# A Mamba2 and mixture-of-experts layer on eight cores: the stage ahead of the first decays laid out anew

**Profiler page.** How to read it: one execution, slowest core, us unless ns; L and a number is a source line. 1 busy time by engine, 2 the same in 40 slices (tenths; PEclk the granted TensorE clock), 3 DMA queues, 4 the chain that set the end, 5 groups by cost and what they waited for, 6 DMA issues and landing times.

```text
span 151.1 us, 2572 instructions; the slowest of 8 cores (147.0 to 151.1 us)
## 1 busy us (share of the span) xinstructions
PE 139.9 (93%) x717; PEld 114.7 (76%) x717; DVE 120.5 (80%) x278; ACT 97.6 (65%) x203; POOL 90.3 (60%) x128
## 2 busy tenths in 40 slices
PE   6749998999999798899999999999999999999991
PEld 4524785877989687788888888888888888888880
DVE  3570297775955849984899999999999999999962
ACT  0363977417736887446898686777877777767530
POOL 2468026354757660007665899977897778974250
PEclk9995999999999999999988889999999999999999
DMA  3584603030153343000410442513331200000002
GB/s 73 119 293 185 253 0 107 4 106 2 37 176 104 104 109 99 4 0 5 137 69 0 118 112 88 138 70 104 104 103 22 90 0 0 0 2 0 7 0 69
DMA packets 5726, 11.38 MB, mean 75 GB/s; under 512 B 1040, under 2 KB 2192, under 8 KB 5712
## 3 DMA queue, kind: packets, MB, share of 16 engines
q1 hardware_dynamic: 4976, 10.89, 24.1%
q10 hardware_dynamic: 736, 0.33, 0.9%
HBM read 10.95 MB, written 0.26 MB: 74 GB/s over the span
## 4 chain that ended last, share of the span: by engine, by line
PE 76%; DVE 10%; DMA 4%; ACT 4%; POOL 2%; ACTq 1%; issue 1%; DVEq 0%
PE bank L941 19%; PE bank L942 18%; PE bank L943 18%; PE bank L951 4%; DMA arena<-in_rows 4%; PE bank L952 3%; DVE arena L701 2%; PE bank L929 2%; PE bank L966 2%; PE bank L1012 1%; PE bank L978 1%; PE bank L1014 1%; ACT L524 1%; ACT L446 1%; PE bank L1013 1%
## 5 line engine op out<-in xcount | busy, mean ns | idle before, releaser
L358 POOL TENSOR_TENSOR w_lo<-w_stage,w_hi 128x384 fp32r<-128x384 f32 x46 | 46.2, 1014 | 36.3 <-ACT w_hi L431 36.3
L941 PE MATMUL bank<-x_hi,w_hi 128*128 128x512 f32 (+1 forms) x116 | 41.8, 360 | 1.4 <-DVE arena L701 1.4
L942 PE MATMUL bank<-x_hi,w_lo 128*128 128x512 f32 (+1 forms) x116 | 40.6, 350 | 0.0
L943 PE MATMUL bank<-x_lo,w_hi 128*128 128x512 f32 (+1 forms) x116 | 40.5, 349 | 0.0
L565 ACT ACTIVATE h_hi<-arena 128x512 fp32r<-128x512 f32 x46 | 28.9, 632 | 12.6 <-PE bank L943 12.5
L402 POOL TENSOR_TENSOR h_lo<-arena,h_hi 128x208 fp32r<-128x208 f32 x46 | 31.5, 696 | 7.6 <-ACT h_hi L565 7.5
L873 DVE TENSOR_TENSOR h_lo<-arena,h_hi 128x304 fp32r<-128x304 f32 x46 | 29.1, 656 | 0.3 <-ACT h_hi L565 0.3
L894 DVE TENSOR_TENSOR arena<-arena,bank 128x512 f32<-128x512 f32 x44 | 28.7, 675 | 0.0
L941 PEld LDWEIGHTS bank<-x_hi,w_hi 128*128 128x128 f32 x116 | 22.2, 192 | 5.2 <-DVE arena L701 2.0
L829 DVE TENSOR_TENSOR arena<-bank,arena 128x512 f32<-128x512 f32 x34 | 23.1, 680 | 2.4 <-PE bank L943 2.4
L560 ACT ACTIVATE arena<-bank 128x512 f32<-128x512 f32 x34 | 20.2, 594 | 6.5 <-PE bank L943 6.4
(11 more groups left out here) (154 smaller groups left out, 172.0 us busy)
## 6 DMA issues: line engine op xcount, KB each, us to landing
w_stage<-in_wall SPq DMA_DIRECT2D x23, 384.0 KB, 3.3
arena<-in_wc SPq DMA_DIRECT2D x3, 256.0 KB, 6.5
arena<-in_wc SPq DMA_DIRECT2D x1, 384.0 KB, 7.5
arena<-in_x SPq DMA_DIRECT2D x2, 64.0 KB, 2.4
arena<-in_x ACTq DMA_DIRECT2D x2, 64.0 KB, 2.8
arena<-in_wc SPq DMA_DIRECT2D x1, 128.0 KB, 5.5
arena<-in_mo SPq DMA_DIRECT2D x1, 128.0 KB, 7.4
out<-arena SPq DMA_DIRECT2D x1, 128.0 KB, 1.7
```

The costliest lines, as they stand in the source:

```text
L358: pool.tensor_tensor(w_lo[:, at], staged(i), w_hi[:, at].bitcast(F32), ALU.subtract).then_inc(wlo_ready, 1)
L941: pe.matmul(o, wk[0], hi, start=first, stop=False)
L942: pe.matmul(o, wk[1], hi, start=False, stop=False)
L943: return pe.matmul(o, wk[0], lo, start=False, stop=final)
```

**Timings so far.**

- time, median of 3 runs: 152.87 us (151.82 to 153.08)
- the profiled execution's own time: 152.95 us
- its span, slowest of 8 cores: 151.1 us (147.0 to 151.1)
- busy: TensorE, VectorE, ScalarE, GpSimd: 93%, 80%, 65%, 60%
- chain that ended last, by engine: TensorE 76%, VectorE 10%, DMA 4%, ScalarE 4%
- 12 warm-up matmuls of TensorE: 1.49 to 6.13 us
- projections of one unit (L951, L952, 8 records): 1.72 us on the chain
- its gate (L966), the product of the output weights (L1049): 0.63 us, 0.48 us
- fill matmuls (two L909 records after the scores): 0.46 us on the chain

**Computes.**

```python
x = x + mamba_both_ways(layernorm(x))        # x: 16 x 256 x 128, float32
x = x + experts(layernorm(x))

# one direction on 64 of the 128 channels; the second on the flipped sequence
z, xBC, dt = split(rmsnorm(u) @ in_w.T)      # 128, 128 + 128 + 128, 2 heads
x, B, C = silu(conv_b + conv4(xBC))          # 4 taps, causal
dt = softplus(dt + dt_bias)
h_t = exp(-dt * exp(A_log)) * h + (dt * x) B_t;   y = h_t C_t + D * x
y = rmsnorm(y * silu(z)) @ outp_w.T          # then both directions @ op_w.T + op_b

# experts: 64 routed (8 chosen of 4 groups) and 2 shared ones, hidden size 88
out = sum_e w_e(t) * (silu(x @ Wg.T) * (x @ Wu.T)) @ Wd.T
```

**Modification.**

- The first transfers: each sequence's tokens come in one transfer, one on each of two queues; the identity is made on GpSimd, and not loaded; four weight transfers move between the queues.
- Bias and A arrive as one row on one partition; ScalarE repeats them along that row, two matmuls with one row turn them into columns, and GpSimd takes e to the power of A_log. ScalarE's table load for that exp falls away.
- Step sizes and gates use the half of the array that holds the direction. Heads of the directions lie 64 partitions apart, so decays have 128 partitions instead of 64.
- The sums of squares, their factors and the output product are done per direction; in the order of work the product of the output weights, the gates, `spread(3)`, `experts_low(0)` and `mask(2)` come earlier; the second fill goes away.

```diff
-        dt_ps = bank[1][:, 0:JT * U * NHD].rearrange("p (j n) -> p j n", j=JT)
+        dtT_ps, decT_ps = bank[6][:, 0:L], bank[6][:, L:2 * L]
+        dt_ps = bank[1][:, 0:L].rearrange("p (j n) -> p j n", j=JT)
+        few_ps = bank[3][:, 0:2]
...
-            sp.dma_start(xt[:, 0, :], x_v[:, 0, :]).then_inc(x_in[0], 16)
+            sp.dma_start(xt[:, 0:JT, :], x_v[:, 0:JT, :]).then_inc(x_in[0], 16)
             sp.dma_start(cols, cols_d).then_inc(cols_in, 16)
-            sp.dma_start(xt[:, JT, :], x_v[:, JT, :]).then_inc(x_in[1], 16)
             sp.dma_start(wc[:, 0, 0:4 * P], wc_d[:, 0, 0:4 * P]).then_inc(inw_in[0], 16)
-            sp.dma_start(wc[:, 0, 4 * P:6 * P], wc_d[:, 0, 4 * P:6 * P]).then_inc(tap0_in, 16)
             sp.dma_start(wc[:, 0, 6 * P:10 * P], wc_d[:, 0, 6 * P:10 * P]).then_inc(taps_in[0], 16)
-            sp.dma_start(wc[:, 1, 0:4 * P], wc_d[:, 1, 0:4 * P]).then_inc(inw_in[1], 16)
             sp.dma_start(wc[:, 1, 4 * P:10 * P], wc_d[:, 1, 4 * P:10 * P]).then_inc(taps_in[1], 16)
-            sp.dma_start(mo_sb[0:HALF, :, :], mo_d).then_inc(mo_in, 16)
             sp.dma_start(gwt, gwt_d).then_inc(gwt_in, 16)
...
             pool.memset(ones, 1.0).then_inc(init_done, 1)
             for s in range(S):
                 pool.memset(stack[s][0][:, 0:3], 0.0).then_inc(pads_ready, 1)
                 pool.memset(stack[s][1][:, L - 1:L + 2], 0.0).then_inc(pads_ready, 1)
+            pool.memset(scan_eye, 1.0).then_inc(eye_ready, 1)
+            pool.memset(w_dt, 0.0).then_inc(wdt_ready, 1)
+            pool.memset(euler, math.e).then_inc(init_done, 1)
+            pool.memset(minus, -1.0).then_inc(init_done, 1)
+            pool.wait_ge(eye_ready, 1)
+            pool.affine_select(ident, ident, [[-1, P]], ALU.is_equal, 0.0, base=0, channel_multiplier=1).then_inc(eye_ready, 1)
             pool.memset(scan_eye[:, P:L], 0.0).then_inc(eye_ready, 1)
-            pool.memset(w_dt, 0.0).then_inc(wdt_ready, 1)
-            pool.wait_ge(init_done, 3)
+            pool.wait_ge(init_done, 4)
+            pool.wait_ge(eye_ready, 3)
+            pool.tensor_copy(scan_eye[:, L:LB], ident).then_inc(eye_ready, 1)
...
+                if s == 0:
+                    pool.wait_ge(wdt_ready, 1)
+                    pool.wait_ge(cols_in, 16)
+                    pool.tensor_tensor(w_dt[:, NHD:W_DT].rearrange("p (r q) -> p r q", r=2)[:, :, 0:NHD], bc(cols[:, WDT:WDT + NHD], 1, 2),
+                                       bc(cols[:, WDT + NHD:WDT + 2 * NHD], 1, 2), ALU.add).then_inc(wdt_ready, 1)
...
-            pool.wait_ge(wdt_ready, 1)
-            pool.wait_ge(cols_in, 16)
-            for r in (U, PICK + U):
-                at = w_dt[:, r:r + D * (W_DT + NHD)].rearrange("p (d q) -> p d q", d=D)[:, :, 0:NHD]
-                pool.tensor_copy(at, cols[:, WDT:WDT + D * NHD].rearrange("p (d h) -> p d h", d=D)).then_inc(wdt_ready, 1)
-            pool.wait_ge(eye_in, 16)
-            pool.tensor_tensor(pick[:, :], ident[0:2 * PICK, 0:D * S * NHD], ident[0:2 * PICK, PICK:PICK + D * S * NHD], ALU.add).then_inc(pick_ready, 1)
-            pool.tensor_copy(scan_eye[:, L:LB], ident).then_inc(eye_ready, 1)
-            pool.wait_ge(u_ready, BT)
+            pool.wait_ge(few_copied, 1)
+            pool.tensor_tensor(minus_a[:, 0:1], euler, dt_col[:, 1:2], ALU.pow).then_inc(ea_ready, 1)
+            pool.wait_ge(ea_ready, 1)
+            pool.tensor_tensor(minus_a[:, 1:2], minus_a[:, 0:1], minus, ALU.mult).then_inc(ea_ready, 1)
...
-            act.dma_start(ident, eye_d).then_inc(eye_in, 16)
-            act.dma_start(xt[:, JT + 1, :], x_v[:, JT + 1, :]).then_inc(x_in[1], 16)
-            for k, row in enumerate((ROW_DTB, ROW_ALOG)):
-                again = rows_d[0:1, row:row + U].to_broadcast([2 * PICK // U, U])
-                act.dma_start(dt_col[0:2 * PICK, k:k + 1], again, allow_slow_non_contiguous=True).then_inc(dtrow_in, 16)
+            act.dma_start(xt[:, JT:BT, :], x_v[:, JT:BT, :]).then_inc(x_in[1], 16)
+            act.dma_start(few[0:1, :], rows_d[0:1, ROW_DTB:ROW_OPB]).then_inc(few_in, 16)
+            act.dma_start(wc[:, 0, 4 * P:6 * P], wc_d[:, 0, 4 * P:6 * P]).then_inc(tap0_in, 16)
+            act.dma_start(wc[:, 1, 0:4 * P], wc_d[:, 1, 0:4 * P]).then_inc(inw_in[1], 16)
+            act.dma_start(mo_sb[0:HALF, :, :], mo_d).then_inc(mo_in, 16)
...
-            act.activation(blank[:, 0:1], still[:, 0:1], ACT.Exp).then_inc(blank_ready, 1)
-            act.wait_ge(dtrow_in, 32)
-            act.activation(minus_a[0:2 * PICK, 0:1], dt_col[0:2 * PICK, 1:2], ACT.Exp).then_inc(ea_ready, 1)
-            act.wait_ge(blank_ready, 1)
             act.activation(blank[:, 0:1], still[:, 0:1], ACT.Softplus).then_inc(blank_ready, 1)
+            act.wait_ge(few_in, 16)
+            act.activation(many[0:1, :].rearrange("p (e k h) -> p e k h", e=2 * D, h=NHD),
+                           bc(few[0:1, :].rearrange("p (e h) -> p e h", h=NHD), 2, HALF // NHD), ACT.Copy).then_inc(many_ready, 1)
...
             act.wait_ge(dtT_ready, 1)
-            act.activation(dtT[0:2 * PICK, :], dtT_ps, ACT.Softplus, bias=dt_col[0:2 * PICK, 0:1]).then_inc(dtT_kept, 1)
+            act.wait_ge(few_copied, 1)
+            act.activation(dtT, dtT_ps, ACT.Softplus, bias=dt_col[:, 0:1]).then_inc(dtT_kept, 1)
             act.wait_ge(dtT_kept, 1)
             act.wait_ge(ea_ready, 2)
-            act.activation(decT_ps, dtT[0:2 * PICK, :], ACT.Exp, scale=minus_a[0:2 * PICK, 1:2]).then_inc(dec_ready, 1)
...
+            silus_xb(3)
             experts_high(0)
+            silus_cz(3)
             keep_x2(0)
-            high_parts(3)
+            high_parts(4)
...
-                dve.wait_ge(x_in[s], JT * 16)
+                dve.wait_ge(x_in[s], 16)
...
-                link(dve.tensor_scalar(variance[:, 0, own], mv[:, own, 1], EPS, None, ALU.add))
-                dve.scalar_tensor_tensor(variance[:, 1, own], variance[:, 0, own], EPS, mv[:, own, 1], ALU.mult, ALU.add).then_inc(variance_ready, 1)
-            for t in range(BT):
-                if t % JT == 0:
-                    dve.wait_ge(factor_ready, t // JT + 1)
-                src = bc(xt[:, t, :].rearrange("p (d c) -> p d c", d=2), 2, 2)
-                dve.tensor_scalar(u2[:, t, :].rearrange("p (d r c) -> p d r c", d=2, r=2), src,
-                                  mv[:, t, 0:1], factor[:, 1, t:t + 1], ALU.subtract, ALU.mult).then_inc(u_ready, 1)
...
+                dve.tensor_scalar(variance[:, 1, own], mv[:, own, 1], 1.0 + EPS, EPS * EPS, ALU.mult, ALU.add).then_inc(variance_ready, 1)
+            def normal(s):
+                dve.wait_ge(factor_ready, s + 1)
+                for t in range(s * JT, s * JT + JT):
+                    src = bc(xt[:, t, :].rearrange("p (d c) -> p d c", d=2), 2, 2)
+                    dve.tensor_scalar(u2[:, t, :].rearrange("p (d r c) -> p d r c", d=2, r=2), src,
+                                      mv[:, t, 0:1], factor[:, 1, t:t + 1], ALU.subtract, ALU.mult).then_inc(u_ready, 1)
+            def second_stack(s):
...
+            normal(0)
+            dve.wait_ge(few_ready, 1)
+            dve.tensor_copy(dt_col, few_ps).then_inc(few_copied, 1)
+            dve.wait_ge(cols_in, 16)
+            dve.wait_ge(pads_ready, 2 * S)
+            normal(1)
+            second_stack(0)
+            second_stack(1)
+            dve.wait_ge(eye_ready, 2)
+            folds = ident.rearrange("p (d r k) -> p d r k", d=D, r=2)[:, :, :, 0:S * NHD]
+            dve.tensor_tensor(pick[:, :, :], folds[:, :, 0, :], folds[:, :, 1, :], ALU.add).then_inc(pick_ready, 1)
+            dve.tensor_scalar(variance[:, 0, :], mv[:, :, 1], EPS, None, ALU.add).then_inc(variance_ready, 1)
...
-            dve.tensor_copy(decT[:, :], decT_ps).then_inc(decT_half, 1)
-            dve.wait_ge(decT_half, 1)
-            low = decT[PICK:2 * PICK, :]
-            dve.tensor_tensor(low, decT_ps[PICK:2 * PICK, :], low.bitcast(F32), ALU.subtract).then_inc(decT_copied, 1)
-            dve.wait_ge(dt_ready, 1)
-            dve.tensor_copy(dt_all, dt_ps).then_inc(dtall_ready, 1)
-            dve.wait_ge(eye_ready, 2)
+            dve.wait_ge(less_ready, 4)
+            dve.tensor_copy(dec_hi[:, :], decT_ps).then_inc(dechi_ready, 1)
+            dve.wait_ge(dechi_ready, 1)
+            dve.scalar_tensor_tensor(decT[:, :], dec_hi[:, :].bitcast(F32), less[:, 0:1], decT_ps, ALU.mult, ALU.add).then_inc(decT_copied, 1)
+            dve.wait_ge(eye_ready, 4)
...
+            experts_low(0)
             weigh_x(2)
+            mask(2)
             scan(3, 2, 4)
-            experts_low(0)
-            mask(2)
...
-            pe.wait_ge(eye_in, 16)
-            for s in range(S):
+            pe.wait_ge(many_ready, 1)
+            pe.wait_ge(init_done, 4)
+            for k in range(2):
+                ins = pe.matmul(few_ps[:, k:k + 1], many[0:1, k * P:k * P + P], ones[0:1, :], start=True, stop=True)
+            ins.then_inc(few_ready, 1)
+            pe.wait_ge(eye_ready, 2)
```

(232 more changed lines are left out.)

7 lines of the change are left out of this document (removed).

**Effect.** Faster: a run takes 3.5% less time than it did.

147.29 us, the median of 4 runs (146.82 to 147.38), against 152.98 us before: ratio 0.9648, 95% interval 0.961 to 0.9686. The change takes 3.5% off, about 5.4 us (4.8 to 6.0). The slowest core's span fell from 151.1 to 145.4 us.

The account below looks back on a forecast made before the run. The prediction took one chain to bound the kernel: late bias and A columns, ScalarE's work behind them, step sizes, decays, spread. It summed 152.87 - 5.6 - 0.4 = 146.9 us, range 144.9 to 149.2.

Parts of the forecast that it names:

- The half clock: Step-size matmuls of the kernel before: 3.42 us from 11.55 us, granted clock 0.50 from 12 to 15 us after idling.
- The first spread at 13.2 us: Start of the spread matmuls, behind the decays: to move from 18.77 to about 13.2 us, a gain of 5.6 us.
- 3.20 was said to stay: From the end of the step sizes to the decays: 3.20 us before, claimed to stay the same.
- The middle at 0.4 us: Behind the first spread: dropping the fill matmuls and the earlier experts_low were to give about 0.4 us more.
- 5.6 + 0.4: The forecast's two gains: 5.6 us at the first spread, 0.4 us from dropped fill matmuls and earlier experts_low.
- The strongest way to not faster: New gaps leave projections, spreads, transposes at half clock; gives back 5 to 6 us, ends at 152.5; within 1%: 0.04.

**Why the prediction came out right, and where its steps missed.**

**The main cause is the row.** Of 3.5% (about 5.4 us), 2.0% (about 3 us, interval 2.0 to 4.1) come from how bias and A reach the chip. With that part alone put into the kernel before, its tiles placed so that nothing else moved, the kernel took 148.60 us, 0.980 of the kernel before on the same chip, and the slowest core's first spread matmul (the first use of the decays on TensorE) came at 15.42 instead of up to 19.37 us. The two column transfers had landed at 8.91 us on the slowest profiled core (7.6 to 9.5 on others), and ScalarE had a table load behind them before it could write the stacks, the shifted copies that the step sizes are made from. The prediction had named this wait as what bounds the kernel, and it held.

**The half clock.** The prediction took the 3.42 us of the step sizes and the clock of 0.50 behind the idle time as one stretch of the path. Three of eight cores had it, and they set the metric: 2.52, 2.96 and 3.42 us where the other five took 2.07. With nothing changed but ten more warm matmuls in that idle time, the kernel took 150.66 instead of 152.18 us. So an estimated 1.5 of the row's 3 us is clock that the wait had cost, and the rest the wait itself; the two overlap and don't add. The Trainium skill ("TensorE: Matmul & The Clock Gate", "Loop structure matters more than you think") says that a long wait between matmuls drops the array to its low clock. The traces agree in part: 0.50 was granted behind 2.19 us of idle time (core 4) and 1.00 behind 0.65 us (core 0), but also 1.00 behind 2.69 us (core 3). Of the five cores that idled over 2 us, three fell.

**The first spread at 13.2 us: missed.** It came at 14.91 on the slowest core, a gain of 3.86 instead of 5.6 us. Two terms were too small. The warm-up was taken to end at 6.1 us, read from one core. On others it ended up to 7.03 us, before and after the change alike; that alone is 0.9. The one-row matmuls that turn bias and A into columns, and their copy, were given half a microsecond. The four records took 0.86 us on the slowest core's chain and 0.60 on most, and the second normalization waits behind them until 8.03. Together they put the end of the second transposes at 9.49 instead of 8.0 us. The last step sizes then ended at 11.6, not 10.0. From there to the decays the trace shows 3.3 us (11.59 to 14.87), where 3.20 was said to stay. The same page of the Trainium skill ("What's actually happening") says that the number of low-clock matmuls at a kernel's start varies from run to run; here the same twelve took 4.5 to 5.5 us on the eight cores of one execution. With eight instead of twelve and all else of the change, the best core's spread came at 12.85 us, the worst only at 14.47; there the transposes took 1.09 us for 0.63, which looks like the low clock, though the granted clock stands at 1.00 in that stretch.

**The middle at 0.4 us: missed the other way.** From the first spread to the transpose of the second sequence's experts' input, the change gained 1.5 us, where the prediction had 0.4 for the dropped fill matmuls and the earlier low parts of the experts. The stretch fell from 33.8 to 32.3 us, on every core. With the order of unit 2, unit 3 and the first half step put back it was 33.2, and span less first spread was 130.6 us against 129.7 with the order of the change on the same chip: 0.9 us. The other 0.6 is not clock, as the slowest cores had 1.00 in this stretch before and after. It stands for the rest of the change, the sums by direction and the output-weight product ahead of the spread among it (that product had taken 0.48 us on the chain before); no run separates them. The last stage, where the prediction had nothing, gained 0.34 on paper, but the slowest core was of one die before (98.56 us) and of the other after (98.22). Cores 4 to 7 took 98.3 to 98.6 us for it before and 98.4 to 98.5 after. So nothing is shown to have been gained there.

**The sum.** 5.6 + 0.4 was forecast, 3.86 + 1.50 + 0.34 was measured between the slowest cores' traces. That 146.9 stands beside 147.29 us is luck in good part, because a front too optimistic by 1.7 and a middle too modest by 1.1 nearly cancel.

**The strongest way to not faster,** a half clock from new gaps, did not come: on the slowest core the granted clock was 1.00 in every stretch from 6 to 60 us. With a longer gap it does come. With the columns put back into the changed kernel, TensorE idled 9.16 us, ran at half clock until past 24 us, and the kernel took 156.77 us.

**Not separated:** the one-queue-per-sequence tokens, the identity made on chip and the half-array matmuls. Together they moved the slowest core's first spread from 15.42 (row alone) to 14.91 us, and the middle one of eight from about 15.0 to about 13.7. Within the row's part, the early landing and the table load that falls away (1.28 us on the chain before) were not tried one without the other either.

**What to carry to other kernels.**

A small operand that lands late can cost twice if TensorE idles for it: the wait, and the half clock behind it. Look at every core's row and clock, since the metric is the slowest core and one core's timeline may not show what the others wait for. Fetch a few numbers as one short row and spread them on chip. And when tiles are added to an arena, try them at its end: here a shift of the others cost 2.0 of the 3 us that the change had brought.

**What was not expected of the hardware.**

- Placement. With 138 float32 columns put ahead of the experts' tiles, GpSimd's 128x208 subtraction went from 693 to 780 ns and VectorE's 128x304 from 637 to 680 on the slowest core's page, and the kernel from 148.60 to 150.64 us (different chips; 0.980 and 0.989 of before). The 46 chunks took 71.4 us instead of 69.4 on every core. Which operands and which distance do it wasn't tried.
- The column transfers carried 0.2 KB each and landed 7.6 to 9.5 us into the kernel before, and at 15.4 us on the slowest core with the columns put back behind two weight transfers. In the kernel after, 128 KB of tokens issued first on the same queue landed 2.8 us after issue.
- A change of ScalarE's table costs 1.32 us between two activations: softplus ends at 12.09, exp begins at 13.41 us in the trace after. The Trainium skill ("ScalarE: Activation LUTs", "What ACT_TABLE_LOAD costs") gives 1283 ns for the load, which agrees with the 1.28 of the row, and about 1380 ns of drain on top for every switch, which the rows here don't show.
